# Attention output normalised into one packed tile per half, turned once and projected with two products, with new step orders

## The chip, the cores and the metric

One Trainium2 chip, all eight cores. Each core computes one of eight batch entries, 512 tokens of 128 features, with the same program and the same weights; no core talks to another. The metric is the device time of the slowest core in us.

## What is computed

Two blocks of the form x + s * silu(g), on a layer norm xn of x. In the first, s is attention with 16 heads of 8 features and g is a mixture of eight experts applied twice (two loops). In the second, s is a mixing layer with phases and running sums followed by a GELU layer, and g is a second mixture of eight experts. The part that the change rewrites is the end of the first attention:

```python
scores = norm * jnp.einsum('hbqk,hbnk->hbqn', Q, K)
attn = jax.nn.softmax(scores, axis=-1)
heads = jnp.einsum('hbqn,hbnv->hbqv', attn, V)
out = jnp.einsum('hbqv,hve->bqe', heads, W_out)
```

## The kernel before

Every engine runs a list of steps written out by hand (PE_ORDER, ACT_ORDER, DVE_ORDER, POOL_ORDER; lines 69 to 114), in that order, and waits on semaphores for what it needs. In PE_ORDER a word such as u.0.5@2 also names the PSUM bank; a step first waits until the former holder of its bank has been read (consumed, L401). unit, s and hida take two banks.

The 512 tokens are four tiles of 128, or two halves of 256. The steps that matter, in order of time: warm and tick are products of ones that are not used; u.L.c is one of 16 expert products of loop L (three f32r products, L392 to L396), silu its activation on ScalarE, y.L.e the second product of expert e (L504), wy its weighting on ScalarE, add its sum on POOL, share the same on VectorE for the last two experts. qk makes queries and keys; cut (ScalarE, then VectorE) cuts them into a high and a low part, and 24 DMAs on SP (L346) stack these. unit.0 to unit.31 are scores used only for row maxima (L520), max their reduction on VectorE (L1026). route_a and route_b are the router of a loop on VectorE. neg and mpt turn the maxima round; by DMA they go into the stacks.

The attention proper has 32 steps: s.v makes the scores of four heads of one half against one tile of keys (L559), exp.v their exponential on ScalarE (L753), pv.v the sum with the values (L568). Four of them make one group of four heads: eight groups n, 0 to 3 for the first half, 4 to 7 for the second. v_aug has 32 columns per head: 8 values, one column of ones (it gives the softmax's denominator), the rest zero. So a group's result lies in PSUM as four heads times 32 rows by 256 queries, and only 8 of each 32 rows are used.

For each group VectorE does o.n, a transpose in blocks of 32 by 32 (L1106), and norm.n: reciprocal of the denominators (L1115), product (L1116), transpose back (L1117) into one of four slots of on. att.h (L576) then projects a half: per group and tile one product, with weights padded to 32 rows per head, accumulated over four groups, eight products in all. x1.h on VectorE adds the residual and takes norm statistics, POOL makes rstd (scale), yn.h normalises, yT.h transposes, and the second block starts: lg1, q and mag (products), tg (tanh on ScalarE), acc, wgt, wc, scan, rot_a, rot_b, mem (VectorE), f and y2 (experts), gain, rank, cw2, rr (its router), bc, hida and hidb, var, ga, gelu, gT, mlpa (residual and bias), mlp, out. Most of these exist for each half.

Of the kernel before, what the change touches and what calls it, by code (L numbers as in the profile page):

```python
# [64 lines left out]
SECOND = dict(wo=GROUPS4 * 128, w_mag=128, w_q=128, w2m=G1, wr1=E1, w1m=CTX * G1)  # L65
# [13 lines left out]
    pv.3 unit.30@0 s.6@6 unit.31@4 pv.4@2 cols@3 s.7@6 s.8@0 pv.5 pv.6 s.9@6 pv.7 mpt.1@0 s.10@4 pv.8@3 s.11@6  # L79
# [3 lines left out]
    rT.0@0 att.1@7 f.0.0@6 f.0.1@7 f.0.2@0 f.0.3@5 yT.1@2 lg1.1@1 mag.1@3 q.1@2 f.1.0@3 f.1.1@1 f.1.2@6 y2.0.0@7  # L83
    y2.0.1 y2.0.2 y2.0.3 rT.1@0 bc.1.0@2 bc.1.1@0 hida.0@4 bc.1.2@3 bc.1.3@0 f.1.3@2 y2.1.0@3 y2.1.1 hidb.0 st.0@6
    hida.1@0 y2.1.2 hidb.1 st.1@6 y2.1.3 mlpa.0@7 mlpa.1@6 gT.0@5 gT.1@4 mlp.0 mlp.1
# [1225 lines left out]
```

## Time and profile before

| | us |
|---|---|
| median of 3 runs | 162.94 (159.68 to 163.74) |
| profiled execution | 160.07 |
| its span, slowest core | 158.3 |
| TensorE busy | 146.2 (92%) |
| VectorE busy | 124.2 (78%) |
| ScalarE busy | 99.6 (63%) |
| POOL busy | 53.3 (34%) |

The span runs from the first to the last instruction of a core. Busy shares are means over stages with different limits, so the stage is to be read first and then the waits in it. PE is TensorE, PEld its weight loads, DVE is VectorE, ACT is ScalarE. A wait stands in brackets behind the instruction that it kept, with what ended it. Matmuls are pipelined and overlap in the rows, so the step from one start to the next is nearer to their cost than their length.

### The profile page before, as it was taken

The numbers are of one execution on the slowest core, as the hardware profiler recorded it, in microseconds if no ns is written. First come the engines' busy times: TensorE is split into PE (matmuls) and PEld (weight loads), VectorE is DVE, ScalarE is ACT, GpSimd is POOL, SyncE is SP. The second block draws the span as 40 slices with busy tenths as digits, with TensorE's granted clock in tenths as the row PEclk, the third lists the DMA queues.
The fourth block names the chain that finished last, engine by engine and source line by source line (L and its number), as shares of the span: only waits on it lengthen the run. The fifth ranks groups of instructions, "written<-read, shape, count | busy, mean of one in ns | idle before, by whom it ended". The sixth has DMA issues, their size and how long they took to land.

```text
span 158.3 us, 3094 instructions; the slowest of 8 cores (156.9 to 158.3 us)
## 1 busy us (share of the span) xinstructions
PE 146.2 (92%) x1126; PEld 107.7 (68%) x1126; DVE 124.2 (78%) x315; ACT 99.6 (63%) x176; POOL 53.3 (34%) x60
## 2 busy tenths in 40 slices
...
GB/s 134 195 285 315 318 106 68 103 108 55 4 0 0 0 0 4 0 17 0 2 4 0 4 10 8 4 0 0 4 2 72 195 4 0 2 0 4 0 0 66
DMA packets 3729, 8.29 MB, mean 52 GB/s; under 512 B 633, under 2 KB 1922, under 8 KB 3330
## 3 DMA queue, kind: packets, MB, share of 16 engines
...
q8 instruction: 9, 0.15, 0.4%
...
HBM read 6.18 MB, written 0.34 MB: 41 GB/s over the span
## 4 chain that ended last, share of the span: by engine, by line
PE 71%; DVE 9%; ACT 5%; DMA 4%; issue 3%; POOL 3%; SPq 2%; DVEq 0%; POOLq 0%
PE ps L504 17%; PE ps L568 7%; PE ps L559 6%; PE ps L520 5%; PE ps L392 5%; PE ps L649 5%; PE ps L396 4%; PE ps L393 4%; PE ps L576 2%; PE ps L631 2%; DMA x_in_sb<-in_x 2%; DMA q_st<-squares 2%; SPq L346 2%; PE ps L492 2%; DVE fr L1141 2%
## 5 line engine op out<-in xcount | busy, mean ns | idle before, releaser
L1026 DVE TENSOR_REDUCE smax<-ps 128x2 f32<-128x1024 f32 x32 | 37.8, 1217 | 8.1 <-PE ps L520 7.8
L753 ACT ACTIVATE probs<-ps 128x1024 f32<-128x1024 f32 x32 | 30.7, 1025 | 3.8 <-PE ps L559 3.7
L504 PEld LDWEIGHTS ps<-w_sb,hid 128*128 128x128 f32 x256 | 30.1, 192 | 2.4 <-issue 1.6
L504 PE MATMUL ps<-w_sb,hid 128*128 128x128 f32 x256 | 31.6, 278 | 0.0
L712 ACT ACTIVATE hid<-ps 128x512 f32<-128x512 f32 x32 | 18.7, 606 | 10.3 <-PE ps L396 9.2
L861 POOL TENSOR_TENSOR z<-z,part_y 128x512 f32<-128x512 f32 x12 | 15.3, 1278 | 23.3 <-ACT part_y L727 23.1
L727 ACT ACTIVATE part_y<-ps,cw 128x128 f32<-128x128 f32 x48 | 13.8, 374 | 11.1 <-PE ps L504 9.2
L568 PE MATMUL ps<-probs,v_aug 128*32 128x256 f32 x256 | 17.8, 386 | 0.2 <-ACT probs L753 0.2
L392 PE MATMUL ps<-x_hi,w_hi 128*128 128x512 f32 x32 | 14.1, 440 | 0.0
L559 PEld LDWEIGHTS ps<-q_st,k_st 32*128 32x128 f32 x128 | 8.9, 183 | 6.7 <-ACT probs L753 3.3
L559 PE MATMUL ps<-q_st,k_st 32*128 32x256 f32 x128 | 13.0, 311 | 0.4 <-DVE o_sb L1106 0.2
L396 PE MATMUL ps<-x_lo,w_hi 128*128 128x512 f32 x32 | 12.7, 397 | 0.0
L393 PE MATMUL ps<-x_hi,w_lo 128*128 128x512 f32 x32 | 12.5, 392 | 0.0
L820 POOL TENSOR_SCALAR rstd_d<-mv 128x2 f32<-128x2 f32 x2 | 0.5, 232 | 35.1 <-DVE mv L919 35.1
L520 PE MATMUL ps<-k_st,q_st 32*128 32x512 f32 x64 | 10.7, 489 | 1.1 <-DMA q_st<-squares 1.1
L568 PEld LDWEIGHTS ps<-probs,v_aug 128*32 128x32 f32 x256 | 6.3, 108 | 6.4 <-ACT probs L753 2.1
L631 PE MATMUL ps<-v_sb,fr 128*128 128x128 f32 x64 | 8.1, 278 | 0.7 <-ACT fr L792 0.7
L631 PEld LDWEIGHTS ps<-v_sb,fr 128*128 128x128 f32 x64 | 7.6, 192 | 0.9 <-ACT fr L792 0.9
L520 PEld LDWEIGHTS ps<-k_st,q_st 32*128 32x128 f32 x64 | 4.3, 181 | 5.5 <-issue 3.3
L392 PEld LDWEIGHTS ps<-x_hi,w_hi 128*128 128x128 f32 x32 | 6.0, 188 | 2.8 <-issue 2.0
L649 PE MATMUL ps<-w1g,work 128*128 128x257 f32 x32 | 7.8, 386 | 0.0
L489 PE MATMUL ps<-ones_row 128*128 128x512 f32 x10 | 6.4, 801 | 1.4 <-DVE ones_row L997 1.4
...
## 6 DMA issues: line engine op xcount, KB each, us to landing
...
```

The source lines that it names most:

```text
L392: e.matmul(u, hi[:, cols], m_hi, start=True, stop=False)
L393: e.matmul(u, lo[:, cols], m_hi, start=False, stop=False)
L396: e.matmul(u, hi[:, cols], m_lo, start=False, stop=True).then_inc(done, 1)
L504: i = e.matmul(bank[:, t * P:(t + 1) * P], hid[:, m % RING, t * P:(t + 1) * P], w2_sb[:, m, :], start=c == 0, stop=c == 1)
L520: i = e.matmul(pair[:, k, :], q_st[rows_, j, t * P:(t + 1) * P], k_st[rows_, j, :], start=True, stop=True)
L559: i = e.matmul(pair[:, g % 2, j % 2 * HS:(j % 2 + 1) * HS], k_st[rows_, j, kt * P:(kt + 1) * P], q_st[rows_, j, span(h)], start=True, stop ...
L568: i = e.matmul(bank[32 * a:32 * a + 32, 0:HS], v_aug[:, kt * H + HJ * g + j, :], probs[:, v % PROBS, a, :], start=kt == 0, stop=kt == NT - ...
L631: i = e.matmul(bank[:, t * P:(t + 1) * P], fr[:, n, k * HS + t * P:k * HS + (t + 1) * P], v2_sb[:, 2 * n + k, :], start=n == k == t == 0, ...
L649: i = e.matmul(pair[:, t % HT, 0:G1 + 1], ctxt[:, c, t * P:(t + 1) * P], w1g[:, c, :], start=c == 0, stop=c == CTX - 1)
L712: a(hid[:, c % RING, :], bank_of("u", loop, c), ACT.Silu).then_inc(w.h_ok, 1)
L753: a(probs[:, v % PROBS].rearrange("p (u c) n -> p u (c n)", u=2), pair_of("s", v), ACT.Exp, scale=float(HD) ** -0.5).then_inc(w.p_ok, 1)
L1026: e.tensor_reduce(smax[:, t, at_:at_ + HJ + 1:HJ], pair_of("unit", n), AX.X, ALU.max).then_inc(w.max_ok, 1)
```

## The change

The product of norm.n now goes into packed, where the eight values of group g take columns 8g to 8g + 7 of each block of 32; after the fourth group packed is turned once into on, which holds 128 full rows. att.h is two products, one per tile, with unpadded weights of 128 columns (512 before). VectorE now waits on its own semaphore norm_ok. The four lists are written anew: the same steps in another order, and in PE_ORDER other banks. Cut to the lines spoken of below:

```diff
-    warm.0@2 warm.1@7 warm.2@1 warm.3@0 warm.4@4 zT@7 xs.0@2 qk.0@4 lg.0@1 u.0.0@6 u.0.1@7 qk.1@3 u.0.2@0 u.0.3@6
-    y.0.0@2 y.0.1@1 u.0.4@5 u.0.5@2 u.0.6@4 u.0.7@7 u.0.8@5 u.0.9@2 y.0.2@1 unit.0@4 unit.1@2 u.0.10@6 u.0.11@7
-    y.0.3@0 y.0.4@6 unit.2@4 y.0.5@7 unit.3@0 unit.4@2 u.0.12@5 u.0.13@4 u.0.14@7 u.0.15@5 unit.5@2 unit.6@0 y.0.6@4
-    unit.7@2 y.0.7@7 tick.0@0 unit.8@2 unit.9@4 unit.10@6 tick.1@1 tick.2@1 v@0 xs.1@2 rows@3 unit.11@0 lg.1@2
-    u.1.0@3 u.1.1@4 u.1.2@5 u.1.3@6 u.1.4@4 unit.12@2 unit.13@0 u.1.5@6 y.1.0@5 u.1.6@7 y.1.1@4 unit.14@6 unit.15@2
-    u.1.7@5 u.1.8@1 y.1.2@4 unit.16@0 unit.17@2 u.1.9@5 y.1.3@6 mpt.0@4 unit.18@0 unit.19@2 y.1.4@7 unit.20@4
-    unit.21@0 u.1.10@6 u.1.11@2 u.1.12@3 u.1.13@6 unit.22@0 unit.23@4 u.1.14@2 u.1.15@3 unit.24@0 unit.25@6 y.1.5@2
-    unit.26@4 s.0@0 y.1.6@3 unit.27@6 s.1@4 y.1.7@2 s.2@0 unit.28@4 s.3@6 pv.0@3 pv.1 s.4@0 s.5@4 unit.29@6 pv.2
...
-    s.12@0 s.13@4 pv.9 pv.10 pv.11 s.14@6 pv.12@1 pv.13 s.15@4 s.16@6 s.17@2 pv.14 pv.15 s.18@4 att.0@0 s.19@6
-    s.20@2 s.21@4 pv.16@1 pv.17 pv.18 pv.19 pv.20@6 yT.0@3 s.22@0 s.23@4 lg1.0@2 q.0@7 s.24@0 pv.21 s.25@2 pv.22
-    s.26@0 pv.23 mag.0@2 s.27@4 pv.24@6 s.28@0 s.29@2 pv.25 pv.26 s.30@4 s.31@0 pv.27 pv.28@7 pv.29 pv.30 pv.31
...
-    hida.1@0 y2.1.2 hidb.1 st.1@6 y2.1.3 mlpa.0@7 mlpa.1@6 gT.0@5 gT.1@4 mlp.0 mlp.1
+    warm.0@7 warm.1@3 warm.2@2 warm.3@7 zT@5 xs.0@6 qk.0@5 lg.0@7 u.0.0@6 u.0.1@7 u.0.2@1 qk.1@3 u.0.3@2 y.0.0@4
+    y.0.1@0 u.0.4@6 u.0.5@2 u.0.6@0 u.0.7@3 y.0.2@7 u.0.8@3 u.0.9@0 u.0.10@2 u.0.11@3 unit.0@4 y.0.3@6 unit.1@2
+    unit.2@0 y.0.4@5 y.0.5@4 unit.3@2 unit.4@6 u.0.12@1 u.0.13@5 u.0.14@2 u.0.15@3 unit.5@6 unit.6@0 unit.7@4
+    y.0.6@2 y.0.7@3 tick.0@4 tick.1@6 tick.2@2 unit.8@6 unit.9@0 warm.4@5 v@4 xs.1@6 rows@3 lg.1@7 u.1.0@4 u.1.1@7
+    u.1.2@5 u.1.3@2 u.1.4@7 u.1.5@6 unit.10@2 unit.11@0 y.1.0@7 unit.12@2 unit.13@4 u.1.6@6 y.1.1@1 unit.14@2
+    unit.15@4 y.1.2@0 u.1.7@6 unit.16@4 unit.17@2 u.1.8@1 u.1.9@7 y.1.3@6 unit.18@4 unit.19@2 mpt.0@0 y.1.4@1
...
+    u.1.15@3 s.0@0 unit.26@4 unit.27@6 y.1.6@2 unit.28@4 s.1@6 s.2@0 y.1.7@3 s.3@4 s.4@0 unit.29@6 pv.0@2 pv.1 s.5@4
...
+    pv.8@3 pv.9 s.13@4 s.14@6 pv.10 pv.11 s.15@4 s.16@0 s.17@2 pv.12@7 pv.13 pv.14 pv.15 s.18@4 pv.16@1 s.19@6
+    s.20@2 s.21@4 att.0@0 pv.17 pv.18 pv.19 s.22@2 pv.20@7 s.23@4 pv.21 yT.0@6 s.24@0 pv.22 s.25@4 lg1.0@3 q.0@1
+    mag.0@0 s.26@4 s.27@2 pv.23 pv.24@6 s.28@0 pv.25 s.29@4 pv.26 s.30@0 s.31@2 pv.27 pv.28@5 pv.29 pv.30 pv.31
...
+    y2.1.2 hida.1@0 hidb.1 st.1@7 y2.1.3 gT.0@5 mlpa.0@3 mlpa.1@0 gT.1@4 mlp.0 mlp.1
...
-    w1hi.0 nT xT.0 silu.0.0 tanh.0 silu.0.1 w1hi.1 silu.0.2 silu.0.3 wy.0.0 cut.0 cut.1 wy.0.1 silu.0.4 silu.0.5
...
-    silu.1.15 wy.1.5 exp.0 exp.1 exp.2 exp.3 exp.4 exp.5 exp.6 gate.0 exp.7 exp.8 exp.9 exp.10 exp.11 exp.12 exp.13
-    exp.14 exp.15 exp.16 exp.17 exp.18 exp.19 exp.20 exp.21 yT.0 exp.22 exp.23 exp.24 exp.25 exp.26 tg.0 exp.27
-    exp.28 exp.29 exp.30 exp.31 root.0 rT.0 sqrt.0 turns.0 yT.1 tg.1 square.0.0 square.0.1 sqrt.1 square.0.2
...
-    squares.1 square.1.3 gelu.0 mix.1 gelu.1 gT.0 gT.1
+    nT w1hi.0 xT.0 silu.0.0 tanh.0 w1hi.1 silu.0.1 cut.0 cut.1 silu.0.2 silu.0.3 wy.0.0 wy.0.1 silu.0.4 silu.0.5
+    silu.0.6 silu.0.7 silu.0.8 silu.0.9 silu.0.10 silu.0.11 v_hi wy.0.2 wy.0.3 wy.0.4 wy.0.5 silu.0.12 silu.0.13
...
+    wy.1.5 silu.1.15 exp.0 exp.1 exp.2 exp.3 exp.4 exp.5 exp.6 exp.7 gate.0 exp.8 exp.9 exp.10 exp.11 exp.12 exp.13
+    exp.14 exp.15 exp.16 exp.17 exp.18 exp.19 exp.20 exp.21 exp.22 exp.23 yT.0 exp.24 exp.25 tg.0 exp.26 exp.27
+    exp.28 exp.29 exp.30 exp.31 root.0 rT.0 sqrt.0 turns.0 yT.1 tg.1 square.0.0 square.0.1 square.0.2 root.1
...
+    square.1.3 gelu.0 mix.0 mix.1 gelu.1 gT.0 gT.1
...
-    max.7 share.0.7 ssq max.8 zs v max.9 split0.1 max.10 max.11 route_a.1 route_b.1 max.12 max.13 max.14 max.15
...
-    yn.0 o.4 norm.4 sg.0 phase.0 split.0 residue.0 o.5 rank.0 wgt.0 wc.0 cw2.0 o.6 norm.5 norm.6 o.7 acc.0 norm.7
-    scan.0 x1.1 rot_a.0 yn.1 recip.0 sg.1 split.1 acc.1 gain.0.0 gain.0.1 gain.0.2 gain.0.3 rank.1 cw2.1 rr.1
-    phase.1 residue.1 gain.1.0 gain.1.1 rot_b.0 mem.0 wgt.1 wc.1 scan.1 gain.1.2 recip.1 rot_a.1 rot_b.1 mem.1 mix.0
-    gain.1.3 var.0 var.1 ga.0 ga.1 mix.1 out.0 out.1
...
+    share.0.6 share.0.7 ssq max.8 zs max.9 v split0.1 route_a.1 route_b.1 max.10 max.11 max.12 max.13 max.14 max.15
...
+    o.4 norm.4 yn.0 split.0 sg.0 phase.0 wgt.0 o.5 residue.0 rank.0 norm.5 o.6 norm.6 cw2.0 o.7 norm.7 wc.0 acc.0
+    x1.1 scan.0 yn.1 recip.0 sg.1 rot_a.0 split.1 gain.0.0 gain.0.1 gain.0.2 rank.1 cw2.1 gain.0.3 rr.1 acc.1
...
+    gain.1.3 var.0 ga.0 var.1 mix.0 ga.1 mix.1 out.0 out.1
...
-    choose add.1.5 scale.0 c0.0 c1.0 sigmoid.0 scale.1 c0.1 sigmoid.1 rot.0 rot.1 c1.1 var.0 var.1
+    choose add.1.5 scale.0 c0.0 c1.0 sigmoid.0 scale.1 rot.0 sigmoid.1 c0.1 rot.1 c1.1 var.0 var.1
...
-        on = part_y[:, :, :, :].rearrange("p a t d -> p (a t d)").rearrange("p (n q) -> p n q", n=GROUPS4)
+        packed, on = sb("packed", [P, HS]), sb("on", [P, HS])
...
-                    for n in range(GROUPS4):
-                        e.wait_ge(w.on_ok, GROUPS4 * h + n + 1)
-                        for t in range(HT):
-                            i = e.matmul(bank[:, t * P:(t + 1) * P], on[:, n, t * P:(t + 1) * P], wo[:, n, :],
-                                         start=n == t == 0, stop=n == GROUPS4 - 1 and t == HT - 1)
+                    e.wait_ge(w.on_ok, h + 1)
+                    for t in range(HT):
+                        i = e.matmul(bank[:, t * P:(t + 1) * P], on[:, t * P:(t + 1) * P], wo, start=True, stop=True)
                     i.then_inc(w.att_ps, 1)
...
-                        e.wait_ge(w.on_ok, n - 1)
+                        e.wait_ge(w.norm_ok, n - 1)
                     e.transpose(o_sb[:, n % 2, :], bank_of("pv", NT * n)[:, 0:HS]).then_inc(w.o_ok, 1)
                 if kind == "norm":
                     n = h
                     e.wait_ge(w.o_ok, n + 1)
-                    if n == 0:
-                        e.wait_ge(w.za_ok, LOOPS * ACT_EXPERTS)
                     if n == GROUPS4:
-                        e.wait_ge(w.att_ps, 1)
-                    parts = o_sb[:, n % 2, :].rearrange("p (b k) -> p b k", k=32)
-                    link(e.reciprocal(oden[:, :, :], parts[:, :, HD:HD + 1]))
-                    link(tt(parts[:, :, 0:HD], parts[:, :, 0:HD], oden[:, :, :].to_broadcast([P, HS // 32, HD]), ALU.mult))
-                    e.transpose(on[:, n % GROUPS4, :], o_sb[:, n % 2, :]).then_inc(w.on_ok, 1)
+                        e.wait_ge(w.on_ok, 1)
+                    g = n % GROUPS4
+                    blocks = o_sb[:, n % 2, :].rearrange("p (b k) -> p b k", k=32)
+                    if n:
+                        e.wait_ge(w.norm_ok, n)
+                    link(e.reciprocal(oden[:, :, :], blocks[:, :, HD:HD + 1]))
+                    tt(packed[:, :].rearrange("p (b k) -> p b k", k=32)[:, :, HD * g:HD * (g + 1)], blocks[:, :, 0:HD],
+                       oden[:, :, :].to_broadcast([P, HS // 32, HD]), ALU.mult).then_inc(w.norm_ok, 1)
+                    if g == GROUPS4 - 1:
+                        e.wait_ge(w.norm_ok, n + 1)
+                        if n >= GROUPS4:
+                            e.wait_ge(w.att_ps, 1)
+                        e.transpose(on[:, :], packed[:, :]).then_inc(w.on_ok, 1)
...
-    by_group = lambda v: np.pad(v.reshape(2, 2, 2, 2, HD, D).transpose(1, 3, 4, 0, 2, 5).reshape(4, HD, GROUPS4 * D),
-                                ((0, 0), (0, 32 - HD), (0, 0))).reshape(P, GROUPS4 * D)
+    by_group = lambda v: v.reshape(2, 2, 2, 2, HD, D).transpose(1, 3, 0, 2, 4, 5).reshape(D, D)
```

## Rows read from the trace of the kernel before

**Rows 1.** Cores: span, mean granted TensorE clock (two of eight).
```profile
core 5: 156.9 us, clock 1.000
core 6: 158.3 us, clock 1.000
```

**Rows 2.** Stages of core 6: window, its length, busy us of each engine (instructions), clock, DMA.
```profile
54.00:83.00 29.00, 29.00 (x214) 23.91 (x213) 25.01 (x44) 17.39 (x41) 8.70 (x7) 1.00 0.01 4
...
99.00:106.00 7.00, 6.54 (x82) 4.52 (x78) 4.58 (x18) 5.14 (x7) 1.18 (x3) 1.00 0.01 2
...
115.00:127.00 12.00, 9.35 (x84) 7.20 (x77) 10.82 (x31) 7.95 (x13) 2.93 (x4) 1.00 0.23 89
...
135.00:150.00 15.00, 15.00 (x96) 13.10 (x95) 13.37 (x34) 11.70 (x21) 3.82 (x7) 1.00 0.01 2
```

**Rows 3.** TensorE in order of time, 20 to 47 us: start, us, instruction, [idle before it].
```profile
26.75 0.63 PE L520 MATMUL ps<-k_st,q_st 32*128 32x512 f32 x4 [1.11 <-DMA q_st<-squares]
...
44.90 1.98 PE L492 MATMUL ps<-ones_row 128*128 128x512 f32 x4
```

**Rows 4.** VectorE in order of time, 52 to 58 us: router's first step, next maxima.
```profile
52.87 0.20 DVE L953 COPY lg<-ps 128x48 f32<-128x48 f32 x1
...
57.65 4.79 DVE L1026 TENSOR_REDUCE smax<-ps 128x2 f32<-128x1024 f32 x4
```

**Rows 5.** Groups by line: count | busy us, mean ns | idle before.
```profile
L576 PE MATMUL ps<-c_second,part_y 128*128 128x128 f32 x32 | 4.0, 278 | 0.0
...
L1117 DVE STREAM_TRANSPOSE part_y<-o_sb 128x256 f32<-128x256 f32 x8 | 3.6, 445 | 0.3
```

**Rows 6.** ScalarE in order of time, 82 to 117 us.
```profile
82.81 3.82 ACT L753 ACTIVATE probs<-ps 128x1024 f32<-128x1024 f32 x4 [1.19 <-PE ps L559]
87.22 1.02 ACT L753 ACTIVATE probs<-ps 128x1024 f32<-128x1024 f32 x1 [0.60 <-PE ps L559]
...
97.05 3.77 ACT L753 ACTIVATE probs<-ps 128x1024 f32<-128x1024 f32 x4 [0.31 <-PE ps L559]
101.71 2.94 ACT L753 ACTIVATE probs<-ps 128x1024 f32<-128x1024 f32 x3 [0.90 <-PE ps L559]
105.21 0.37 ACT L757 COPY yT<-ps 128x256 f32<-128x256 f32 x1 [0.55 <-PE ps L378]
105.99 4.77 ACT L753 ACTIVATE probs<-ps 128x1024 f32<-128x1024 f32 x5 [0.41 <-PE ps L559]
...
111.37 4.77 ACT L753 ACTIVATE probs<-ps 128x1024 f32<-128x1024 f32 x5
```

**Rows 7.** VectorE in order of time, 117 to 151 us.
```profile
117.28 0.65 DVE L1168 TENSOR_TENSOR_SCAN acc<-hid,ones_row 128x256 f32<-128x256 f32 x1
...
120.02 0.42 DVE L1145 SCALAR_TENSOR_TENSOR x<-ps,gate 128x256 f32<-128x256 f32 x1
...
129.44 0.70 DVE L1180 TENSOR_SCALAR sp<-sp 128x16 f32<-128x16 f32 x1
...
150.09 0.88 DVE L1232 SCALAR_TENSOR_TENSOR w_sb<-ps,rstd_v,b_all 128x256 f32<-128x256 f32 x2 [0.26 <-POOL rstd_v L821]
```

**Rows 8.** TensorE in order of time: the projection of the first half, a residual product.
```profile
99.12 2.05 PE L576 MATMUL ps<-c_second,part_y 128*128 128x128 f32 x16
...
149.34 0.69 PE L663 MATMUL ps<-rows_sb,ones 1*128 1x256 f32 x2
```

**Rows 9.** Weight loads of TensorE in order of time, 4 to 9 us.
```profile
4.16 0.34 PEld L489 LDWEIGHTS ps<-ones_row 128*128 128x128 f32 x1 [0.52 <-issue]
5.01 0.24 PEld L489 LDWEIGHTS ps<-ones_row 128*128 128x128 f32 x1 [0.52 <-issue]
...
6.36 0.19 PEld L489 LDWEIGHTS ps<-ones_row 128*128 128x128 f32 x1 [0.24 <-issue]
6.79 0.19 PEld L489 LDWEIGHTS ps<-ones_row 128*128 128x128 f32 x1 [0.24 <-issue]
8.36 0.42 PEld L378 LDWEIGHTS ps<-c_first,z 128*128 128x128 f32 x4 [1.38 <-issue]
```

More of the change, by code:

```diff
@@ L64 @@
 THIRD = dict(wv=128, wr=GROUPS + E0, lower=128, pos=S)
[L65 removed]
+SECOND = dict(wo=128, w_mag=128, w_q=128, w2m=G1, wr1=E1, w1m=CTX * G1)
 W1_FIRST = 4
 PE_ORDER = """
[L71 to L85 removed]
@@ new lines @@
+    unit.15@4 y.1.2@0 u.1.7@6 unit.16@4 unit.17@2 u.1.8@1 u.1.9@7 y.1.3@6 unit.18@4 unit.19@2 mpt.0@0 y.1.4@1
+    unit.20@4 u.1.10@6 u.1.11@3 unit.21@0 unit.22@6 u.1.12@2 u.1.13@4 unit.23@0 u.1.14@3 unit.24@4 unit.25@6 y.1.5@2
+    u.1.15@3 s.0@0 unit.26@4 unit.27@6 y.1.6@2 unit.28@4 s.1@6 s.2@0 y.1.7@3 s.3@4 s.4@0 unit.29@6 pv.0@2 pv.1 s.5@4
+    s.6@6 pv.2 unit.30@0 pv.3 s.7@4 unit.31@6 pv.4@3 s.8@0 s.9@4 pv.5 pv.6 mpt.1@6 s.10@0 cols@7 pv.7 s.11@4 s.12@0
+    pv.8@3 pv.9 s.13@4 s.14@6 pv.10 pv.11 s.15@4 s.16@0 s.17@2 pv.12@7 pv.13 pv.14 pv.15 s.18@4 pv.16@1 s.19@6
@@ new lines @@
+    s.20@2 s.21@4 att.0@0 pv.17 pv.18 pv.19 s.22@2 pv.20@7 s.23@4 pv.21 yT.0@6 s.24@0 pv.22 s.25@4 lg1.0@3 q.0@1
+    mag.0@0 s.26@4 s.27@2 pv.23 pv.24@6 s.28@0 pv.25 s.29@4 pv.26 s.30@0 s.31@2 pv.27 pv.28@5 pv.29 pv.30 pv.31
+    rT.0@6 att.1@7 f.0.0@1 f.0.1@5 f.0.2@0 yT.1@7 lg1.1@7 mag.1@2 q.1@4 f.0.3@7 f.1.0@6 f.1.1@3 y2.0.0@2 y2.0.1
+    y2.0.2 f.1.2@1 rT.1@5 y2.0.3 bc.1.0@4 bc.1.1@7 bc.1.2@0 hida.0@4 bc.1.3@0 f.1.3@7 hidb.0 y2.1.0@6 st.0@3 y2.1.1
+    y2.1.2 hida.1@0 hidb.1 st.1@7 y2.1.3 gT.0@5 mlpa.0@3 mlpa.1@0 gT.1@4 mlp.0 mlp.1
```

18 lines of the change are left out of this document (9 added, 9 removed).

## The prediction

> **What bounds the kernel now.** I read the cores first [rows 1]: the spans lie between 156.9 and 158.3 us, and core 6, the slowest, is the one whose rows stand here. The profiled execution took 160.07 us, so 1.77 us lie around its span. It is 2.87 below the median of the three runs shown (162.94) and 0.39 above the lowest (159.68). The sum below is made against 160.07 and is meant for an execution like it.
>
> Then the stages [rows 2]. The reader is to see who has no idle time in each. In 54 to 83 us (second loop of experts, row maxima) TensorE is busy 29.00 of 29 us, and no other engine reaches that: a TensorE instruction taken out there is time taken out. In 99 to 106 us TensorE has 6.54 of 7.00. In 115 to 127 us it falls to 9.35 of 12.00 while VectorE has 10.82: there the end is set by a VectorE chain. In 135 to 150 us TensorE (15.00) and VectorE (13.37) are both near full. So this change is priced separately in four places: the wait at 26 us, the maxima, the attention (83 to 116 us) and the tail behind the last exponential.
>
> Last I read the waits of single engines in order of time. TensorE has one long wait before the attention: at 26.75 us, 1.11 us for a DMA that stacks the queries [rows 3]. ScalarE, which makes 32 exponentials in the attention, waits for scores: 1.19 and 0.60 us early, then 0.90, 0.55 and 0.41 us [rows 6]. Five exponentials in a row took 4.77 us, 0.954 each.
>
> **The change part by part.**
>
> *Projection.* Eight products per half become two. L576 shows 32 records for two halves; a group of 16, one half's, took 2.05 us at 99.12 us [rows 5, 8]. Two products are 4 records, a quarter: 0.5 us. TensorE gets back 1.5 us per half.
>
> *Normalising.* Of eight second transposes (L1117, 445 ns each [rows 5]) six go, 2.7 us of VectorE in all. Reciprocal and product stay, one per group. The new waits of VectorE on itself (norm_ok) replace the old links, so I cost them at nothing; the upper bound is one link's worth per group, under 0.1 us. Behind them on VectorE stands the next step of the list, and only o.7, norm.7 and x1.1 are waited for at once. The output weights shrink from 512 to 128 columns: 192 KB less of loading behind which nothing waits in these rows, so nothing.
>
> *The wait at 26 us.* The new order cuts the queries ahead of silu.0.2 and makes u.0.8 to u.0.11 and y.0.2 before unit.0, where before two of these products stood behind it. The stacks' 24 transfers on SP's queue are issued earlier and asked for later, so the 1.11 us go; behind them on SP stands only the store of the maxima, far later. The casts now delay silu.0.2 and silu.0.3, which y.0.1 waits for; y.0.0 covers that with 16 records of the projection's shape (2.05 us [rows 8]), and uncovered it would cost about 1 us. What is late next is silu.0.8, which u.0.11's bank waits for; v_hi moves behind silu.0.11 to make room. Bounds: 0, since core 5 ended 1.4 us earlier [rows 1] and may have had less of this wait, to 1.11. I take 1.1, as the metric is the slowest core.
>
> *Filler and maxima.* One of five warming products moves from the start to just ahead of the values' product, where the list now has tick.0 to tick.2, two units and warm.4. Two such fillers took 1.98 us at 44.90 us [rows 3], about 0.9 each. unit.10 leaves this place, so TensorE reaches the transposes of the second loop some 0.2 us late. The second router (route_a.1, route_b.1) moves ahead of max.10 and max.11: it held VectorE from 52.87 to 57.65 us, 4.8 us [rows 4], and unit.12 now has to wait for the bank that max.10 frees. TensorE has six products u.1 and y.1.0 to do meanwhile, so I count 0.2 us (0 if these hide all; 2.4 us at most, for two maxima used to be done by then and four took 4.79 us [rows 4]). Together +0.4 us.
>
> *Attention.* u.1.15 moves behind y.1.5 and two scores stand together ahead of y.1.7, which feeds ScalarE during the early waits (1.19 and 0.60 us [rows 6]): 0 to 1.8, I take 0.45, because the bank of s.2 still waits for the first exponential. Later att.0 moves behind s.21 and costs 1.5 us less, so the 0.90 us wait goes; yT.0 on ScalarE moves behind exp.23, which removes the 0.55 and 0.41. From exp.15 to exp.31 ScalarE took 97.05 to 116.14, 19.1 us. Its work there is 17 exponentials at 0.954, 0.37 for yT.0, and for tg.0 at most the 0.61 us between the end of the group at 105.99 and the one at 111.37, say 0.5: 17.1 us. The cover is not complete: lg1.0, q.0 and mag.0 now stand in one row ahead of s.26, and tg.0 stands ahead of exp.26, so ScalarE waits for mag.0 about 0.7 us, and some 0.3 us more go at yT.0. So I take 1.86 less 1.0, 0.85 us (0 to 1.86).
>
> Sum to the end of the last exponential: -1.1 + 0.4 - 0.45 - 0.85 = -2.0 us; it ends near 114.1 instead of 116.14.
>
> *Tail.* att.1 is shorter by 1.5 us, but I cost the gain at nothing. It was done just before x1.1 at 120.02 [rows 7]; now VectorE has wc.0 (two steps of x1.1's size, 0.42 each [rows 7], done earlier until now) and acc.0 (0.65) ahead of x1.1, and the normalising of group 7 has to be finished first. x1.1 so begins about 3.9 us behind the last exponential, as before (120.02 - 116.14). scan.0 (twice 0.65) takes the place of rot_a.0 in the wait for POOL's rstd, so rot_a.0 adds 0.8 to the chain; the 0.70 us step at 129.44 may fall to its plain length, for POOL's rotation now runs ahead of sigmoid.1 and no longer beside it (0 to 0.5). Net +0.3. At the end ga.0 (0.88 for two [rows 7]) stands ahead of var.1 and delays it and ga.1, and mlpa.1 takes the bank of hida.1, so it waits for ga.1. Before, TensorE did both residual products (from 149.34 us [rows 8]) without that wait; now one of the two, about 1.3 us, is no longer covered, while gT.0 in front and one table load fewer on ScalarE give most of it back: +0.2. The tail grows by 0.5 (from -1.5, if att.1 counts in full, to +1.2).
>
> Sum: 160.07 - 2.0 + 0.5 = 158.57, called 158.6 us.
>
> *One rule against the change.* At the start of the span two loads of warming weights stood 0.85 us apart (4.16 and 5.01), later 0.43, as at 6.36 and 6.79 [rows 9]: TensorE started at 1.2 GHz and had reached 2.4 before its first useful product, and the granted clock of the slowest core over the span is 1.000 [rows 1]. The Trainium skill (TensorE: Matmul & The Clock Gate, "What's actually happening") says that the slow clock is the default and that activity releases it, so one warming product fewer speaks against this change. By the rows the clock stays, as it stayed over the gap of 1.38 us of the weight loads before 8.36; by that rule it could fall, which is the third rival, 160.7 us.
>
> **The rivals.**
>
> 1. *All that is saved counts.* TensorE is the bound up to 83 us and ScalarE after it. If the filler and the waits for max.10 do not show (0.4 back), both early waits (1.8 instead of 0.45) and 1.4 of the later 1.86 go, and the tail keeps its length, then the end is 158.6 - 0.4 - 1.35 - 0.55 - 0.5 = 155.8 us. For it: TensorE's 29.00 of 29 and three late waits with names. Against it: TensorE has 6.54 of 7.00 in 99 to 106 [rows 2] beside those waits, and VectorE's 10.82 of 12 takes no shorter att.1.
>
> 2. *The gain is given back in the tail.* rot_a.0, acc.1 behind rr.1 and ga.0 ahead of var.1 are all on VectorE, which is the bound there. If none of the cover holds, the tail grows by 1.2 and the early exponentials gain nothing: 158.6 + 0.7 + 0.45 = 159.8 us, no change. For it: 13.37 of 15 us. Against it: TensorE is as full there and has the same work.
>
> 3. *The clock falls at the start.* The warming ends 0.9 us earlier, so the gap before the first transposes grows from 1.38 to about 2.2 us. If TensorE goes back to 1.2 GHz, each us at that level costs half of it; it was slow for the first 4 us or so here, which costs 2.1: 160.7 us, within 2%. Slower by over 2% (163.3) needs 4.7 us, so 9.4 us at the low level. Against it: the clock stayed over a gap of 1.38. This is the one mechanism that ends on the other side.
>
> **How the numbers follow.** Forecast (157.0 to 159.6) 0.45; rival 1 (below 156.9) 0.28; rival 2 (159.6 to 160.5) 0.14; rival 3 0.13, of which 0.07 are beyond 2%. Some 2%, 3.2 us, is what a measurement of this kernel can tell from no change. Rival 1 is faster by over 2%: 0.28. Forecast, rival 2 and the mild part of rival 3 lie within: 0.45 + 0.14 + 0.06 = 0.65. Slower 0.07. The range runs from rival 1 (155.8, with 0.2 for its rounding) to rival 3's mild case with the tail's upper bound (160.7 + 0.7): 155.6 to 161.4.
>
> **What would show it.** Right: no wait for the stacks ahead of unit.0; four records of about 0.5 us at the projection; ScalarE without its waits of 0.90, 0.55 and 0.41 us but with one ahead of tg.0; the last exponential ends near 114.1; from there to the end of the span 42 to 43 us, as before (158.3 - 116.14 = 42.2). Wrong: unit.12 to unit.15 waiting for maxima by more than 0.5 us; a last exponential before 112.5 (rival 1); a tail over 43.3 us (rival 2); a granted clock below 1.000 in the first 16 us (rival 3).

## The result, and the profile after

The changed kernel took 161.28 us (median of 9 executions), the kernel before 162.94 (also of 9); the ratio is 1.0068 (95% interval 1.0046 to 1.0090). Some executions of either kernel take several us longer, with cores at a lower clock (five of these nine of the kernel before, one of the changed), and all ratios and core means leave them out, so that an interval is wide or missing where few are left. Within 2% this is no change, but its sign is settled: about 1.1 us slower, where I forecast 1.5 us faster. The time lies in the range, the direction is wrong. The profiled execution took 160.97 us, its span was 159.2.

Cores of the changed kernel (compare [rows 1]):

```profile
core 5: 157.9 us, clock 0.989
core 6: 158.5 us, clock 0.989
core 7: 159.2 us, clock 0.979
```

All eight cores are under 1.000 (of the kernel before only core 3 was, at 0.986), and stages of core 7, columns as in [rows 2], show where:

```profile
54.00:83.00 29.00, 28.96 (x208) 22.72 (x209) 25.82 (x32) 17.13 (x39) 8.67 (x7) 1.00 0.01 4
99.00:106.00 7.00, 6.83 (x89) 3.53 (x82) 4.42 (x17) 6.69 (x8) 0.90 (x2) 1.00 0.01 2
115.00:127.00 12.00, 6.91 (x53) 4.99 (x46) 10.49 (x30) 6.89 (x11) 3.40 (x5) 0.84 0.21 88
127.00:135.00 8.00, 8.00 (x58) 7.80 (x57) 7.52 (x24) 4.78 (x9) 3.18 (x2) 0.82 0.01 2
135.00:150.00 15.00, 14.80 (x96) 13.19 (x95) 13.40 (x33) 10.35 (x21) 2.98 (x5) 1.00 0.00 1
```

```profile
121.00:123.00 2.00, 0.00 (x0) 0.00 (x0) 1.48 (x4) 1.01 (x3) 1.92 (x4) 1.00 0.47 197
123.00:125.00 2.00, 0.66 (x2) 0.29 (x2) 1.97 (x5) 0.41 (x2) 0.64 (x1) 0.52 0.79 328
125.00:127.00 2.00, 1.92 (x7) 1.77 (x8) 1.46 (x4) 1.24 (x1) 0.56 (x1) 0.50 0.00 0
127.00:129.00 2.00, 2.00 (x9) 1.82 (x8) 1.93 (x6) 0.98 (x2) 2.00 (x1) 0.50 0.00 0
129.00:131.00 2.00, 2.00 (x16) 2.00 (x15) 1.93 (x6) 1.98 (x4) 1.18 (x2) 0.77 0.04 8
131.00:133.00 2.00, 2.00 (x21) 2.00 (x20) 1.73 (x10) 0.63 (x1) 0.00 (x0) 1.00 0.00 0
```

TensorE does nothing from 121 to 123 us; then its granted clock is 0.50, the 1.2 GHz level, until about 130. In order of time, TensorE (compare [rows 3, 8]):

```profile
27.64 0.50 PE L520 MATMUL ps<-k_st,q_st 32*128 32x512 f32 x2
...
101.67 0.71 PE L575 MATMUL ps<-c_second,on 128*128 128x128 f32 x4
...
117.83 0.68 PE L575 MATMUL ps<-c_second,on 128*128 128x128 f32 x4 [0.32 <-DVE on L1121]
...
123.87 0.66 PE L378 MATMUL ps<-c_first,yn 128*128 128x128 f32 x2 [3.23 <-DVE yn L1157]
125.08 0.99 PE L589 MATMUL ps<-c_second,yT 128*128 128x8 f32 x4 [0.55 <-ACT yT L755]
```

The wait for the stacks is gone, the projection is 0.68 us. But with att.1 short and f.0.3 moved behind q.1, TensorE waits 3.23 us for yn.1 ahead of yT.1, where core 6 of the kernel before waited 0.41: some 1.3 us more from att.1, 0.7 from f.0.3 and 0.8 from a longer yn.1. VectorE, then GpSimd, at that place:

```profile
122.31 1.42 DVE L1157 TENSOR_SCALAR yn<-x,mv,rstd_d 128x128 f32<-128x128 f32 x2 [0.52 <-POOL rstd_d L819]
```

```profile
122.24 0.72 POOL L886 TENSOR_TENSOR wc<-scan,hid 128x256 f32<-128x256 f32 x1
122.92 0.72 POOL L887 TENSOR_TENSOR ws<-scan,hid 128x256 f32<-128x256 f32 x1
```

yn.1 takes 1.42 us for two tiles, and GpSimd's rot.0, now ahead of sigmoid.1, covers just that time. ScalarE (compare [rows 6]):

```profile
76.90 1.14 ACT L725 ACTIVATE part_y<-ps,cw 128x128 f32<-128x128 f32 x4 [1.82 <-PE ps L504]
77.92 0.61 ACT L710 ACTIVATE hid<-ps 128x512 f32<-128x512 f32 x1
78.55 1.28 ACT L751 ACT_TABLE_LOAD   x1
79.84 1.02 ACT L751 ACTIVATE probs<-ps 128x1024 f32<-128x1024 f32 x1
...
104.35 2.02 ACT L751 ACTIVATE probs<-ps 128x1024 f32<-128x1024 f32 x2 [0.31 <-PE ps L559]
106.41 0.37 ACT L755 COPY yT<-ps 128x256 f32<-128x256 f32 x1
...
109.35 0.48 ACT L758 ACTIVATE hid<-ps,b_mag_half 128x256 f32<-128x256 f32 x1 [0.42 <-PE ps L582]
109.85 5.61 ACT L751 ACTIVATE probs<-ps 128x1024 f32<-128x1024 f32 x6
```

The last exponential ends at 115.46 (109.85 + 5.61), not at 114.1, and 43.7 us follow (159.2 - 115.46) where 42.2 did before.

One core is a poor witness for half a microsecond. So this table, with the names of the experiments below, has medians over the eight cores of each profiled execution, read from each core's order of time: start of the first exponential, end of the last, duration of yn.1, and the tail from the last exponential's end to VectorE's last step. The last column is the mean core span (of the kernel before, over the several comparisons). The changed kernel itself gave 158.68 and, run again on another chip, 158.84, with its first exponential at 79.62: differences of 0.2 us between the rows show little.

| kernel | first exp | last exp ends | yn.1 | tail | mean span |
|---|---|---|---|---|---|
| before | 78.95 | 115.42 | 0.60 | 39.88 | 157.6 to 158.1 |
| changed | 79.47 | 115.09 | 1.42 | 41.48 | 158.68 |
| hold6 | 79.35 | 115.00 | 1.43 | 40.97 | 158.55 |
| pool_back | 79.47 | 115.15 | 0.60 | 40.68 | 158.06 |
| hold_pool | 79.62 | 115.24 | 0.60 | 40.35 | 158.20 |
| mid_back | 78.96 | 114.58 | 1.42 | 41.11 | 158.39 |
| pack_only | 79.53 | 116.62 | 0.60 | 39.77 | 158.45 |
| orders_only | 79.32 | 116.73 | 1.42 | 42.44 | 161.35 |
| mid_pool | 78.82 | 114.43 | 0.60 | 40.34 | 157.24 |
| mid_pool_hold | 78.69 | 114.32 | 0.60 | 40.32 | 156.96 |
| four_edits | 78.95 | 114.59 | 0.60 | 40.33 | 157.25 |

### The profile page after: what moved, and what is told of

It is laid out like the page before. It is cut to its first block, busy times and chain, and to the rows that moved or that the text cites. A ratio compares the mean times of both kernels' runs of the same rounds, so it can differ in the third digit from the quotient of the medians.

```text
span 159.2 us, 3049 instructions; the slowest of 8 cores (157.9 to 159.2 us)
## 1 busy us (share of the span) xinstructions
PE 146.8 (92%) x1102; PEld 107.0 (67%) x1102; DVE 123.7 (78%) x309; ACT 98.4 (62%) x175; POOL 54.4 (34%) x60
## 4 chain that ended last, share of the span: by engine, by line
PE 58%; DVE 23%; DMA 8%; issue 5%; POOL 2%; SPq 1%; POOLq 0%; ACT 0%; DVEq 0%
PE ps L504 19%; DMA w_sb<-in_w 8%; PE ps L568 6%; PE ps L559 5%; PE ps L392 5%; PE ps L520 5%; PE ps L396 4%; PE ps L393 4%; DVE fr L1145 3%; PE ps L492 2%; SPq L333 1%; DVE yn L1157 1%; PE ps L671 1%; DVE o_sb L1104 1%; DVE inv L1210 1%
## 5 line engine op out<-in xcount | busy, mean ns | idle before, releaser
L559 PE MATMUL ps<-q_st,k_st 32*128 32x256 f32 x128 | 13.9, 318 | 0.5 <-DVE smax L1024 0.3
L520 PE MATMUL ps<-k_st,q_st 32*128 32x512 f32 x64 | 10.1, 488 | 0.0
L489 PE MATMUL ps<-ones_row 128*128 128x512 f32 x10 | 7.6, 916 | 1.4 <-DVE ones_row L995 1.4
L396 PEld LDWEIGHTS ps<-x_lo,w_hi 128*128 128x128 f32 x32 | 6.0, 188 | 1.6 <-DVE x_lo L925 0.3
```

The lines of the kernel that those rows point to most:

```text
L396: e.matmul(u, hi[:, cols], m_lo, start=False, stop=True).then_inc(done, 1)
L520: i = e.matmul(pair[:, k, :], q_st[rows_, j, t * P:(t + 1) * P], k_st[rows_, j, :], start=True, stop=True)
L559: i = e.matmul(pair[:, g % 2, j % 2 * HS:(j % 2 + 1) * HS], k_st[rows_, j, kt * P:(kt + 1) * P], q_st[rows_, j, span(h)], start=True, stop ...
```

## The experiments

Theory: the loss sits in the tail (an idle TensorE whose clock falls, and rot.0 over yn.1), and the front's gain is lost before the exponentials. Rivals: VectorE sets the tail whatever the clock; the packed tile itself loses; the end order (ga.0, mlpa.1) loses. Orders are quoted by their changed words.

**The clock alone (hold6).** Six unused products fill the gap.

```diff
-f.0.2@0 yT.1@7
+f.0.2@0 hold.0@3 hold.1@3 hold.2@3 hold.3@3 hold.4@3 hold.5@3 yT.1@7
```

> The changed kernel with six unused TensorE products (128 x 256, about 0.43 us each at full clock) put behind f.0.2 and ahead of yT.1, into a bank that nobody reads: they fill the 3.2 us in which TensorE waits for yn.1, and nothing else is changed. Theory 1 (TensorE idles, its granted clock then falls to 0.50 for some 6 us, and that costs time): the granted clock of 123 to 131 us is back near 1.00, yT.1 takes 0.41 instead of 0.66 us and lg1.1 0.58 instead of 0.99, and the time falls by 0.6 to 1.2 us against the changed kernel: ratio to the kernel before 0.999 to 1.003 instead of 1.007. Rival A (the low clock is there but lies under VectorE's chain): the clock is back and the ratio stays at 1.006 to 1.008. Rival B (the fall has another cause than idleness): the clock stays at 0.50 in that stretch.

Ratio 1.0043 (0.9976 to 1.0109). TensorE on its slowest core, then windows there:

```profile
120.86 2.75 PE L551 MATMUL ps<-ones_row,ones 128*128 128x256 f32 x12
124.25 0.41 PE L378 MATMUL ps<-c_first,yn 128*128 128x128 f32 x2 [0.64 <-DVE yn L1157]
125.22 0.58 PE L589 MATMUL ps<-c_second,yT 128*128 128x8 f32 x4 [0.55 <-ACT yT L755]
```

```profile
123.00:125.00 2.00, 1.03 (x5) 0.39 (x3) 1.97 (x5) 0.30 (x1) 1.02 (x2) 1.00 0.72 287
125.00:127.00 2.00, 1.78 (x12) 1.71 (x13) 1.93 (x5) 1.83 (x3) 0.67 (x1) 1.00 0.00 0
```

The idle time is the cause of the fall: filled, the clock stays, and 0.66 and 0.99 become 0.41 and 0.58. The tail is 0.5 us shorter in the profiled execution; the mean span is 0.13 shorter, which the spread between chips could make. Theory 1 is right on the cause; the price is nearer to rival A.

**GpSimd's order (pool_back).**

```diff
-scale.1 rot.0 sigmoid.1 c0.1 rot.1
+scale.1 c0.1 sigmoid.1 rot.0 rot.1
```

> The changed kernel with GpSimd's order of before: rot.0 behind c0.1 and sigmoid.1 again, not ahead of sigmoid.1. Theory 1 (GpSimd's two products of rot.0 lie over yn.1 and make it 1.42 us long instead of 0.60): yn.1 takes 0.60 us again, what follows starts 0.8 us earlier, TensorE's idle time ahead of yT.1 falls from 3.2 to about 2.4 us; the locked rank sum of half 1 may become 0.70 us long again (+0.5): the time falls by 0.3 to 0.8 us, ratio to the kernel before 1.002 to 1.005. Rival (yn.1 is not on the path that sets the end, or the lock only moves): ratio 1.006 to 1.008, the 0.8 us appearing in another VectorE row.

160.75 us, ratio 1.0013 (0.9958 to 1.0067); the mean span falls by 0.62. VectorE:

```profile
122.03 0.60 DVE L1157 TENSOR_SCALAR yn<-x,mv,rstd_d 128x128 f32<-128x128 f32 x2 [0.53 <-POOL rstd_d L819]
```

The collision was real and on the path. rot.0 took 0.72 and 0.72 us beside yn.1 and 0.73 and 0.73 without it: only VectorE paid. With this agrees the Trainium skill (SBUF — State Buffer, section "SBUF: two separate sides"): the ports that the two engines share are an exclusive lock, and of a GpSimd operation and a VectorE one that needs them, the first to start holds them for its whole instruction. Part of the collision only moved, as the rival had it: a VectorE step that now stands beside rot.0 (the first comparison of the rank) takes 0.49 us instead of 0.29.

**Both (hold_pool),** with four products instead of six.

> Both edits at once, on the changed kernel: GpSimd's order of before, and four unused products of 0.43 us behind f.0.2 (the idle time to fill is expected to be about 2.4 us). Theory 1: both effects add: clock 1.00 in the tail, yn.1 0.60 us, the time 1.2 to 2.0 us under the changed kernel, ratio to the kernel before 0.994 to 0.999. Rival (the two cover each other, since the same chain runs through both): no better than the better of the two alone.

161.12 us, ratio 1.0057 (0.9960 to 1.0154). The tail is the shortest so far (40.35), yet the time is no better than with pool_back alone. The spread says why. Mean core spans by the core's mean clock (number of cores over the executions counted):

| kernel | 0.995 and more | 0.983 to 0.995 | 0.970 to 0.983 |
|---|---|---|---|
| changed | none | 158.10 (18) | 158.91 (46) |
| hold6 | 158.34 (26) | 159.48 (6) | none |
| hold_pool | 157.68 (32) | 159.09 (15) | 161.40 (1) |
| best1 | 157.34 (52) | 158.97 (20) | none |
| nofill | 156.87 (37) | 158.45 (11) | none |
| mid_pool | none | 156.96 (24) | 157.65 (16) |
| mid_pool_hold | 156.96 (40) | none | none |
| four_edits | 157.25 (56) | none | none |

Some cores now fall at another place (131 to 139 us, below) and end 1.4 us later; the metric is the slowest of eight.

**The end of the second loop (mid_back).**

```diff
-y.1.4@1 unit.20@4 u.1.10@6 u.1.11@3 unit.21@0 unit.22@6 ... y.1.5@2 u.1.15@3 s.0@0
+y.1.4@7 unit.20@4 unit.21@0 u.1.10@6 u.1.11@2 ... u.1.15@3 unit.24@0 unit.25@6 y.1.5@2 s.0@0
-wy.1.5 silu.1.15 exp.0
+silu.1.15 wy.1.5 exp.0
```

> The changed kernel with the end of the second expert loop ordered as before on TensorE and ScalarE: unit.20 and unit.21 together, u.1.15 ahead of y.1.5, silu.1.15 ahead of wy.1.5 (some banks exchanged for it); the two scores ahead of y.1.7 stay. Theory 1 (the gain of the removed stall is lost here: TensorE changes more often between the two kinds of products, each change opening 0.24 to 0.37 us between its weight loads, and silu.1.15, 0.61 us, stands ahead of the exponentials' table load): the first exponential begins 0.4 to 0.8 us earlier (median over the cores 79.47 in the changed kernel, 78.7 to 79.1 here), the last one 0.3 to 0.6 us earlier, ratio to the kernel before 1.003 to 1.005. Rival (TensorE simply has the same products to do up to there, so no order gains): the first exponential stays at 79.3 to 79.6 and the ratio at 1.006 to 1.008.

160.91 us, ratio 1.0046 (1.0028 to 1.0064); first and last exponential 0.51 us earlier. ScalarE of core 2:

```profile
76.32 1.14 ACT L723 ACTIVATE part_y<-ps,cw 128x128 f32<-128x128 f32 x4 [1.83 <-PE ps L502]
77.48 1.28 ACT L749 ACT_TABLE_LOAD   x1
78.77 1.02 ACT L749 ACTIVATE probs<-ps 128x1024 f32<-128x1024 f32 x1
```

Nothing stands between wy.1.5 and the table load; in the changed kernel silu.1.15 did. How much of the 0.51 is that and how much the fewer changes of product on TensorE, the run does not part.

**The end (tail_back).** VectorE's order, then TensorE's.

```diff
-var.0 ga.0 var.1 mix.0 ga.1 mix.1
+var.0 var.1 ga.0 ga.1 mix.0 mix.1
-gT.0@5 mlpa.0@3 mlpa.1@0 gT.1@4
+mlpa.0@3 mlpa.1@7 gT.0@5 gT.1@4
```

> The changed kernel with the end ordered as before: var.1 ahead of ga.0 on VectorE, mlpa.0 and mlpa.1 ahead of gT.0 on TensorE, mlpa.1 in bank 7 (freed by var.1) instead of bank 0 (freed by ga.1). Theory 1 (ga.0 waits for GpSimd's rstd_v and holds var.1 behind it, so ga.1 comes 0.8 us later against the last gain than before): ga.1 follows the last gain by 4.0 us instead of 4.9, and the span is 0.3 to 0.6 us shorter; ratio to the kernel before 1.003 to 1.005. Rival (the two orders cost the same, as transposes and residual products only change places): within 0.1 us, ratio 1.006 to 1.008.

161.63 us, ratio 1.0094 (1.0062 to 1.0125), mean span 159.05: no gain. My theory of it fell: ga.1 starts earlier behind the last gain (3.90 us against 4.17, medians over the cores), but VectorE's last step comes 9.83 us behind that gain, in the changed kernel 9.63. In the kernel before it came 9.29 us behind it. So this edit did not bring back the end of before: y2.1.2 still stands ahead of hida.1 and mix.0 behind ga.1. It can't show that the new end is the better one. One difference is in VectorE's var.1, the kernel before first, then this run:

```profile
147.66 0.16 DVE L1221 COPY stat<-ps 128x2 f32<-128x2 f32 x1 [0.42 <-PE ps L649]
```

```profile
149.33 0.16 DVE L1224 COPY stat<-ps 128x2 f32<-128x2 f32 x1 [1.01 <-PE ps L646]
```

Both halves' gT stand together here and their copies are waited for, as long as in the kernel before (0.24 us); TensorE:

```profile
153.45 1.04 PE L655 MATMUL ps<-c_first,w_sb 128*128 128x128 f32 x8
154.72 2.05 PE L670 MATMUL ps<-c_second,w_sb 128*128 128x128 f32 x16 [0.24 <-ACT w_sb L803]
```

**The border of the loops (unit8).**

```diff
-tick.0@4 tick.1@6 tick.2@2 unit.8@6 unit.9@0
+tick.0@4 unit.8@6 unit.9@0 tick.1@2 tick.2@2
```

> The changed kernel with unit.8 and unit.9 behind tick.0, as before, instead of behind tick.2. Theory 1 (three ticks of 0.9 us ahead of unit.8 make its maximum, max.8, late; VectorE has it in front of the scaling of z, zs, on which the second loop waits): max.8 loses its wait of 0.48 us, zs begins 0.3 to 0.5 us earlier (median over the cores 45.97), and so do xs.1 and the first exponential; ratio to the kernel before 1.003 to 1.005. Rival (zs then waits for GpSimd's rstd instead): under 0.15 us, ratio 1.006 to 1.008.

161.10 us, ratio 1.0062 (1.0039 to 1.0085), first exponential 0.14 us earlier: the rival.

**These and four holds together (best1).**

> The changed kernel with all of these: GpSimd's order of before, the end of the second loop and the end of the kernel as before, unit.8 behind tick.0, and four unused products of 0.43 us behind f.0.2. Theory 1 (separate losses that add): the sum of the single gains, 0.6 + 0.3 + 0.5 + 0.4 + 0.4 us against the changed kernel, so 158.9 to 159.6 us where the changed kernel takes 161.3: ratio to the kernel before 0.990 to 0.997. Rival (one chain takes the place of the other): 0.999 to 1.003.

160.89 us, ratio 1.0048 (0.9987 to 1.0109). Nearer to the rival's number, but not for its reason. Cores 0 and 7 of one execution, the same two windows:

```profile
131.00:135.00 4.00, 2.82 (x21) 2.17 (x19) 3.73 (x13) 2.02 (x5) 0.00 (x0) 1.00 0.00 0
135.00:139.00 4.00, 3.80 (x20) 3.08 (x20) 3.90 (x11) 3.97 (x8) 0.00 (x0) 1.00 0.00 2
```

```profile
131.00:135.00 4.00, 2.80 (x17) 2.27 (x18) 3.79 (x11) 2.70 (x7) 0.00 (x0) 0.96 0.00 0
135.00:139.00 4.00, 4.00 (x13) 2.72 (x12) 3.90 (x10) 3.71 (x7) 0.00 (x0) 0.61 0.01 2
```

Same work, same gap (1.18 us ahead of rT.1), but core 7's clock falls where TensorE is full: it ends at 159.0 us, core 0 at 158.0.

**Both gaps filled (mid_pool_hold), and the same without any product (mid_pool).** The end is left as the change has it.

```diff
-f.1.2@1 rT.1@5
+f.1.2@1 hold.4@5 hold.5@5 rT.1@5
```

> The changed kernel with GpSimd's order of before, the end of the second loop as before, unit.8 behind tick.0, and unused products in both idle stretches of TensorE in the tail: four ahead of yT.1, two ahead of rT.1 (in the bank that rT.1 then takes). Theory 1 (what the change loses is a clock that falls behind an idle TensorE, and where the first gap is filled a second one of 1.18 us, ahead of rT.1, lets it fall in 135 to 139 us on some cores, which then end 1.6 us later): with both filled no core falls under a clock of 0.995 before the last products, all spans lie in 156.3 to 157.8 us, ratio to the kernel before 0.990 to 0.996. Rival (the low clock of those cores only goes along with something else that makes them late): as many cores at 158.5 to 159.9 as without the two products, ratio 0.999 to 1.005.

159.19 us; spans 156.8 to 157.3 in the profiled execution, no core under 0.995 in the executions counted (table above).

> The same without any unused product: the difference to the run with them is the price of the clock. Theory 1: clock near 0.50 from 123 us for some 5 us on most cores, spans 157.5 to 158.7, ratio 0.998 to 1.002. Rival: same time as with the products.

159.76 us, mean span 157.24. So the products are worth 0.28 us of the mean span here, 0.57 us of the slowest core's time, less than theory 1 had. The fall near 123 us is cheap (cores at 0.989 end like those at full clock); where it lasts longer it costs 0.7.

**The arithmetic alone (pack_only, pack_att), and the orders alone (orders_only).**

> The new normalisation, turn and projection alone, with all four engine orders of the kernel before. Theory 1 (the arithmetic change is good and the new orders lose in the tail): the stall on the stack transfer at 26.75 us stays, the exponentials from exp.16 on come about 0.9 us earlier, the last one at about 115.2 us, and x1.1 0.3 us closer behind it; f.0.3 stands ahead of yT.1 again, so TensorE idles under 1.5 us there and the clock stays near 1.00: span 157.0 to 157.8, ratio 0.992 to 0.997. Rival (the packed tile itself loses: two links in VectorE's chain where there was one, and a shorter att.1 that lets the clock fall in any order): ratio 1.000 to 1.005, with a low clock near 123 us.

162.19 us, ratio 1.0063 (0.9950 to 1.0175). The mean span is 158.45, on the same chip 158.14 before: no gain of the packed tile shows in the old orders. TensorE's order of time and a window of core 1:

```profile
99.66 1.13 PE L575 MATMUL ps<-c_second,on 128*128 128x128 f32 x4 [1.21 <-DVE on L1121]
```

```profile
99.00:106.00 7.00, 6.34 (x52) 3.99 (x56) 2.89 (x13) 4.04 (x5) 0.90 (x2) 0.55 0.01 2
```

att.0 needs the turn of all four groups, so it waits where eight products used to start group by group [rows 8]. All eight cores wait 1.21 us there, and on six of them the clock over this window falls (0.55 here, 0.76 on the five others).

```diff
-s.18@4 att.0@0 s.19@6 s.20@2 s.21@4
+s.18@4 s.19@6 s.20@2 s.21@4 att.0@0
```

> The new normalisation, turn and projection with the orders of the kernel before, except that att.0 stands behind s.21 instead of s.18 (as the change has it). Theory 1 (the packed tile is turned only once all four groups are normalised, so att.0 at its old place waits 1.21 us, TensorE stands still and its granted clock is 0.55 over 99 to 106 us): the wait ahead of att.0 falls under 0.3 us, the clock in 99 to 106 is 1.00, the last exponential ends at 115.0 to 115.6 (median over the cores; 116.62 with att.0 at its old place, 115.42 before), ratio to the kernel before 0.995 to 1.000. Rival (ScalarE waits for the scores for other reasons): the last exponential ends at 116 or later, ratio over 1.003.

167.85 us. Half of theory 1 held: att.0 waits no more. Its numbers fell (last exponential at 116.94): behind the later att.0 the value products pv.16 to pv.20 stand in a row, and then TensorE waits for yn.0. On core 0 it idles 1.15 us there, and the stage behind that gap, which it fills, runs near half clock; cores 3, 5 and 7 had the same wait and kept the clock. So 167.85 is the time of one to three late cores; most others end before 160. Core 0 in order of time, then windows:

```profile
104.95 0.41 PE L377 MATMUL ps<-c_first,yn 128*128 128x128 f32 x2 [1.15 <-DVE yn L1156]
```

```profile
99.00:106.00 7.00, 4.91 (x60) 2.88 (x62) 3.79 (x15) 4.40 (x6) 0.99 (x3) 1.00 0.01 2
106.00:115.00 9.00, 9.00 (x54) 4.27 (x50) 4.59 (x16) 5.49 (x6) 4.19 (x3) 0.53 0.00 0
```

> The kernel before (eight products per half, a turn for each group) with all four new orders. Theory 1 (the orders are made for the packed tile; with att.1 at its old 2 us the idle time ahead of yT.1 is 1.5 us shorter, but VectorE has 2.7 us of turns more in the attention): last exponential 0.5 to 1.0 us later than in the changed kernel, clock in 123 to 131 higher than there, ratio to the kernel before 1.005 to 1.012. Rival (the arithmetic brings nothing, the orders are all): the same ratio as the changed kernel, 1.007, with the same last exponential.

163.94 us, mean span 161.35, more than theory 1 had. Under the new orders the packed tile is worth 2.5 us (161.35 - 158.84, both on one chip), some 1.5 of it up to the end of the last exponential; under the old ones no gain shows. The clock was higher than in the changed kernel from 123 to 127 us, as I had expected, but lower from 127 to 131 (0.50 to 0.62 on the eight cores, there 0.60 to 0.89).

**What is left at the border (border; then nofill).** On top of mid_pool_hold:

```diff
-max.6 max.7 share.0.6 share.0.7 ssq max.8 zs max.9 v split0.1
+max.6 share.0.6 share.0.7 ssq max.7 zs max.8 v split0.1 max.9
```

> The version with GpSimd's order, the end of the second loop and the filled gaps, and in addition VectorE's order at the border of the two loops: share.0.6, share.0.7 and ssq ahead of max.7, zs ahead of max.8, max.9 behind split0.1 (tick.0, xs.1 and five products u.1 take other banks for it). Theory 1 (at the border VectorE sets the time: its maxima max.7 and max.8 stand ahead of the sums and the scaling on which the second loop waits, and swallow half of what the removed stall gave): ssq ends 0.4 to 0.6 us earlier against tick.0 than in the changed kernel (2.72 us behind it by the medians), xs.1 and the first exponential begin 0.3 to 0.6 us earlier, spans 156.3 to 156.8 as median. Rival (the second router or TensorE takes the place of that chain): first exponential within 0.15 us of 78.7, the same span.

160.19 us, ratio 1.0004 (0.9987 to 1.0021). ssq and zs come 0.35 us earlier, but xs.1 0.48 later and the first exponential at 79.84, 1.15 later, so neither theory held. The place where it is lost I read as v's bank, which now waits for max.7; no run tested that.

> The same version without border's edit and without warm.4, the unused product that the change moved to this place. Theory 1 (VectorE's chain sets the border, so the product lies in a gap): xs.1 and the first exponential stay within 0.15 us, the gap before v or xs.1 grows by the 0.9 us, the time stays within 0.2 us of the version with it. Rival, the step of the prediction (the filler costs TensorE 0.2 us or more here): xs.1 and the first exponential come 0.2 to 0.9 us earlier, and so does the end.

160.50 us, ratio 1.0018 (1.0002 to 1.0035), the first exponential at 78.74 against 78.69: the filler costs no time that shows, though xs.1 comes 0.33 earlier. But it holds the clock: without it 11 of 48 cores are under 0.995, with it none (border, on the same chip). Cores 3 and 4 without it:

```profile
46.00:52.00 6.00, 6.00 (x30) 4.50 (x31) 5.69 (x21) 2.78 (x7) 0.00 (x0) 1.00 0.00 0
```

```profile
46.00:52.00 6.00, 5.98 (x24) 4.40 (x25) 5.60 (x21) 2.27 (x5) 0.00 (x0) 0.77 0.00 0
```

**On one chip (four_edits, changed_again).** The changed kernel, and it with GpSimd's order, the second loop's end and the six products.

> The changed kernel with only the edits that showed an effect: GpSimd's order of before, the end of the second loop as before, four unused products ahead of yT.1 and two ahead of rT.1 (unit.8 left where the change has it). Theory 1 (these are the places where the change loses): spans of 156.5 to 157.7 us on all cores, 2.0 us under the changed kernel on the same chip, ratio to the kernel before 0.991 to 0.997. Rival (unit.8 behind tick.0 was needed for it): 0.3 us or more later than that.

> The changed kernel itself, on the same chip as the version with the edits, so that the two can be set side by side: 160.9 to 161.5 us, ratio to the kernel before 1.005 to 1.009, core clocks between 0.975 and 0.989.

159.50 us, ratio 0.9953 (0.9934 to 0.9973), against 161.53 us, ratio 1.0058 (1.0016 to 1.0101). The named places carry 2.0 us by the medians, 1.6 by the mean spans (158.84 and 157.25), and this version beats both kernels, the one before by 0.5%: under 2%, but clear of the noise. mid_pool_hold differs from it only by unit.8 and unit.9 behind tick.0; its mean span was 0.29 shorter, so the rival holds in part.

## Why the prediction was wrong

By the medians over the cores the four parts came out at -0.66, +1.18, -0.85 and +1.6 us, together +1.3, where I had -1.1, +0.4, -1.3 and +0.5.

*The wait at 26 us (-1.1).* The wait is gone, but the size came from core 6, whose wait was the longest. By the median the first tick after the first loop starts 0.66 us earlier (42.28 to 41.62).

*Filler and maxima (+0.4).* This step failed, as the first of two: from that tick to the first exponential 1.2 us were lost (-0.66 became +0.52). 0.3 go at the border; as I read it, because share.0.6 now stands behind max.7 (with the maxima behind the sums, ssq came 0.35 earlier in border; a gain in time was not shown). unit.10 and unit.11, 0.22 each, moved into the second loop, where TensorE is full; I counted only that one leaves, and no run tested it. 0.5 are the order of the loop's end (mid_back): I credited moving u.1.15 behind y.1.5 with earlier scores and missed silu.1.15, 0.61 us, between wy.1.5 and the table load. The filler itself costs no time (nofill), and no wait for the maxima shows: TensorE is busy 28.96 of 29.00 us from 54 to 83.

*Early and later exponentials (-0.45, -0.85).* From the first exponential's start to the last one's end the medians gave 36.47 before and 35.62 after: 0.85 gained of 1.3. The waits of 0.90, 0.55 and 0.41 are gone or smaller; the one ahead of tg.0 came, 0.42 for my 0.7.

*Tail (+0.5).* This is the second step that failed. Measured +1.6 (39.88 to 41.48), nearly 1.3 of it ahead of the last gain's end, 0.34 behind it. Two lines were wrong. I let GpSimd's rotation, moved ahead of sigmoid.1, relieve the step at 129.44 (0 to 0.5): that step went from 0.70 to 0.63 only, and the rotation now lay over yn.1, on the path, for 0.8. And "I cost the gain at nothing" for att.1 stopped one step short: the time saved had to become idle time, and f.0.3, which would have filled it, moved too; the clock fell. Without these two the tail is +0.45 (four_edits), and 0.34 of that is the end: my +0.2 for ga.0 and mlpa.1 had the right sign and was too small (9.29 to 9.63 us from the last gain to VectorE's last step). How much of it these two steps carry no run shows. That att.1 gained nothing up to yn.1 was luck: x1.1 began 0.37 us earlier behind the last exponential (3.51 against 3.88), but GpSimd's two steps for rstd, now beside scan.0, took 0.47 and 1.00 us instead of 0.27 and 0.76, and yn.1 began 6.85 us behind it, before 6.87.

*The rivals.* Rival 2 had the place: its sign, a tail over 43.3 us, came (43.7). But it put the loss at 159.8, short of 161, and its causes (rot_a.0, acc.1, ga.0) were not the main ones. Rival 3 had the mechanism and the wrong place: at the start nothing was lost (the first useful products took 0.63 us in both kernels), and the clock fell behind the 3.23 us gap of the tail. With what I quoted from the Trainium skill (TensorE: Matmul & The Clock Gate, "What's actually happening") the trace agrees, only in another stage: I weighed the rule where an unused product was taken away and not where a useful one was.
